# Reordering one recurrence step: summing split in two, own PSUM banks for the chains

## The edit

TensorE's order inside a step is rewritten. `running` is split: `sums(j)` (the 512-column matmul) is issued earlier or between other products, and `add_state` does the four 32-row matmuls of two groups `j` alternately. `turn_out` goes to bank 4. The scores of the two inner iterations (`b0`, `b1`) stand side by side, behind the transposes of both states, and the two input updates (`pb0`, `pb1`) get a bank and a normalisation chain each instead of one merged chain. On VectorE the query's normalisation (`qh`) moves behind `wok`; on ScalarE the eviction of the outputs (`oev`) moves behind the two widenings. Several waits go, and the memset ahead of the recurrence covers all nine widened tiles instead of one. The widenings stay on the engines where they were.

The diff, cut to its core:

```diff
...
-            def running(j, w_out):
-
-                mm = pe.matmul(bank[6 + j % 2][:], causal, kv[:, j], start=True, stop=False, skip_group_check=True)
-                rows = slice(j * NST, (j + 1) * NST)
+            def sums(j):
+
+                return pe.matmul(bank[6 + j % 2][:], causal, kv[:, j], start=True, stop=False, skip_group_check=True)
+
+            def add_state(js, w_out):
+
                 for a in range(INNER):
-                    dst = bank[6 + j % 2][:].rearrange("q (p a d) -> q p a d", p=PP, a=INNER)[:, :, a]
-                    mm = pe.matmul(dst, pick_row[rows, a], w_out[rows].rearrange("q (p d) -> q p d", p=PP),
-                                   start=False, stop=(a == INNER - 1), skip_group_check=True)
+                    for j in js:
+                        rows = slice(j * NST, (j + 1) * NST)
+                        dst = bank[6 + j % 2][:].rearrange("q (p a d) -> q p a d", p=PP, a=INNER)[:, :, a]
+                        mm = pe.matmul(dst, pick_row[rows, a], w_out[rows].rearrange("q (p d) -> q p d", p=PP),
+                                       start=False, stop=(a == INNER - 1), skip_group_check=True)
                 return mm
 
             def turn_out():
 
                 for j in range(JJ):
-                    mm = pe.transpose(bank[6][:, j * P:(j + 1) * P], o_tok[:, j], ident[:])
+                    mm = pe.transpose(bank[4][:, j * P:(j + 1) * P], o_tok[:, j], ident[:])
...
-                    pe.transpose(bank[3][:, 2 * P:3 * P], e_1, ident[:]).then_inc(mine.mark("te1"), 1)
-
+                    pe.transpose(bank[0][:, 3 * P:4 * P], e_1, ident[:]).then_inc(mine.mark("te1"), 1)
+
+                    pe.wait_ge(act.sem, act.before(c, "rv3"))
+                    pe.wait_ge(pool.sem, pool.before(c, "kv0"))
+                    sums(0)
+                    pe.wait_ge(pool.sem, pool.before(c, "kv1"))
+                    sums(1)
+                    pe.wait_ge(act.sem, act.at(c, "e2"))
+                    pe.transpose(bank[2][:, 2 * P:3 * P], e_2, ident[:]).then_inc(mine.mark("te2"), 1)
                     pe.wait_ge(pool.sem, pool.before(c, "sb3"))
-                    pe.wait_ge(act.sem, act.before(c, "rv3"))
+                    pe.wait_ge(act.sem, act.before(c, "oev"))
                     turn_out().then_inc(mine.mark("ot"), 1)
-                    pe.wait_ge(act.sem, act.at(c, "oev"))
-                    pe.wait_ge(pool.sem, pool.before(c, "kv0"))
-                    running(0, w_out_2[(i - 1) % 2]).then_inc(mine.mark("r0"), 1)
-                    pe.wait_ge(act.sem, act.at(c, "e2"))
-                    pe.transpose(bank[0][:, 3 * P:4 * P], e_2, ident[:]).then_inc(mine.mark("te2"), 1)
-                    pe.wait_ge(pool.sem, pool.before(c, "kv1"))
-                    running(1, w_out_2[(i - 1) % 2]).then_inc(mine.mark("r1"), 1)
+                    add_state((0, 1), before_last).then_inc(mine.mark("r01"), 1)
 
                     pe.wait_ge(rows_loaded[i % 2], 16 * 2 * JJ * (n * (CPR // 2) + i // 2 + 1))
                     for h in range(2):
                         pe.wait_ge(dve.sem, dve.at(c, f"xk{h}"))
-                        mm = updates(grid(bank[4][:, 0:PP * ROW17], ROW17), pb_kh, v_rows[i % 2], (2 * h, 2 * h + 1))
+                        mm = updates(grid(bank[3][:, 0:PP * ROW17], ROW17), pb_kh, v_rows[i % 2], (2 * h, 2 * h + 1))
                     mm.then_inc(mine.mark("khv"), 1)
...
                     pe.wait_ge(dve.sem, dve.at(c, "wok"))
-                    pe.transpose(bank[3][:, 0:P], w_out_k, ident[:]).then_inc(mine.mark("two"), 1)
+                    pe.transpose(bank[3][:, 3 * P:4 * P], w_out_k, ident[:]).then_inc(mine.mark("two"), 1)
+                    pe.wait_ge(dve.sem, dve.at(c, "wo1"))
+                    pe.transpose(bank[0][:, 2 * P:3 * P], w_out_1, ident[:]).then_inc(mine.mark("tw1"), 1)
+                    pe.wait_ge(act.sem, act.at(c, "rv0"))
+                    pe.wait_ge(pool.sem, pool.before(c, "kv2"))
+                    sums(2)
                     for h in range(2):
                         pe.wait_ge(dve.sem, dve.at(c, f"xo{h}"))
-                        mm = scores(grid(bank[4][:, 2 * P:3 * P], CHUNK), st_out1, v_blk[buf][:, :, :, now], (2 * h, 2 * h + 1))
+                        mm = scores(grid(bank[2][:, 2 * P:3 * P], CHUNK), st_out1, v_blk[buf][:, :, :, now], (2 * h, 2 * h + 1))
                     mm.then_inc(mine.mark("b0"), 1)
-                    pe.wait_ge(dve.sem, dve.at(c, "wo1"))
-                    pe.transpose(bank[3][:, P:2 * P], w_out_1, ident[:]).then_inc(mine.mark("tw1"), 1)
-                    pe.wait_ge(act.sem, act.at(c, "rv0"))
-                    pe.wait_ge(pool.sem, pool.before(c, "kv2"))
-                    running(2, w_out_2[(i - 1) % 2]).then_inc(mine.mark("r2"), 1)
                     for h in range(2):
                         pe.wait_ge(dve.sem, dve.at(c, f"xw{h}"))
-                        mm = scores(grid(bank[2][:, 2 * P:3 * P], CHUNK), st_out2, v_blk[buf][:, :, :, now], (2 * h, 2 * h + 1))
+                        mm = scores(grid(bank[1][:, 2 * P:3 * P], CHUNK), st_out2, v_blk[buf][:, :, :, now], (2 * h, 2 * h + 1))
                     mm.then_inc(mine.mark("b1"), 1)
                     pe.wait_ge(act.sem, act.at(c, "rv1"))
                     pe.wait_ge(pool.sem, pool.before(c, "kv3"))
-                    running(3, w_out_2[(i - 1) % 2]).then_inc(mine.mark("r3"), 1)
-
-                    for r in range(2):
-                        pe.wait_ge(act.sem, act.at(c, f"eb{r}"))
-                        pe.transpose(bank[(4, 2)[r]][:, 3 * P:4 * P], e_b[:, r], ident[:]).then_inc(mine.mark(f"tb{r}"), 1)
-                    pe.wait_ge(act.sem, act.at(c, "khc"))
-                    for r in range(2):
+                    sums(3)
+                    pe.wait_ge(act.sem, act.at(c, "eb0"))
+                    pe.transpose(bank[2][:, 3 * P:4 * P], e_b[:, 0], ident[:]).then_inc(mine.mark("tb0"), 1)
+                    pe.wait_ge(act.sem, act.at(c, "eb1"))
+                    pe.transpose(bank[1][:, 3 * P:4 * P], e_b[:, 1], ident[:]).then_inc(mine.mark("tb1"), 1)
+                    add_state((2, 3), before_last).then_inc(mine.mark("r23"), 1)
+                    for r, b in enumerate((3, 0)):
                         for h in range(2):
                             pe.wait_ge(dve.sem, dve.at(c, f"xb{r}{h}"))
-                            dst = grid(bank[5][:, r * PP * ROW17:(r + 1) * PP * ROW17], ROW17)
-                            mm = updates(dst, pb_in[r], k_rows[i % 2], (2 * h, 2 * h + 1))
+                            mm = updates(grid(bank[b][:, 0:PP * ROW17], ROW17), pb_in[r], k_rows[i % 2], (2 * h, 2 * h + 1))
                         mm.then_inc(mine.mark(f"pb{r}"), 1)
+                    pe.wait_ge(dve.sem, dve.at(c, "wi1"))
+                    pe.transpose(bank[2][:, 0:P], w_in_1, ident[:]).then_inc(mine.mark("ti1"), 1)
                     pe.wait_ge(dve.sem, dve.at(c, "wi"))
-                    if i == 0:
-                        pe.wait_ge(st_dve.sem, st_dve.at(0, "x1"))
-                    pe.transpose(bank[3][:, 3 * P:4 * P], w_in_now, ident[:]).then_inc(mine.mark("ti"), 1)
-                    pe.transpose(bank[4][:, 0:P], w_in_1, ident[:]).then_inc(mine.mark("ti1"), 1)
+                    pe.transpose(bank[1][:, 0:P], w_in_now, ident[:]).then_inc(mine.mark("ti"), 1)
...
+                    act.wait_ge(dve.sem, dve.at(c, "ksub"))
+                    act.activation(bank[1][:, 0:2 * P], e_k, ACT.Exp).then_inc(mine.mark("ek"), 1)
+                    act.wait_ge(dve.sem, dve.at(c, "xsub"))
+                    act.activation(e_2, e_2, ACT.Exp, scale=attn).then_inc(mine.mark("e2"), 1)
+                    act.wait_ge(pe.sem, pe.at(c, "te2"))
+                    spread(pb_2, bank[2][:, 2 * P:3 * P]).then_inc(mine.mark("x2"), 1)
+                    act.wait_ge(pe.sem, pe.at(c, "te1"))
+                    spread(pb_1, bank[0][:, 3 * P:4 * P]).then_inc(mine.mark("x1"), 1)
+                    act.wait_ge(dve.sem, dve.at(c, "xk1"))
+                    act.wait_ge(pool.sem, pool.before(c, "kv3"))
+                    act.activation(k_hat, bank[5][:, 0:P], ACT.Copy).then_inc(mine.mark("khc"), 1)
                     act.wait_ge(pe.sem, pe.at(c, "ot"))
                     past = (i - 2) % CPR
                     if past % CPB == 0:
                         act.wait_ge(o_stored[past // CPB], 16 * JJ * n)
                     out_cols(past // CPB, past % CPB).then_inc(mine.mark("oev"), 1)
-                    act.wait_ge(dve.sem, dve.at(c, "ksub"))
-                    act.activation(bank[1][:, 0:2 * P], e_k, ACT.Exp).then_inc(mine.mark("ek"), 1)
-                    act.wait_ge(dve.sem, dve.at(c, "xsub"))
-                    act.activation(e_2, e_2, ACT.Exp, scale=attn).then_inc(mine.mark("e2"), 1)
-                    act.wait_ge(pe.sem, pe.at(c, "te2"))
-                    act.wait_ge(pe.sem, pe.before(c, "p2v"))
```

(109 more changed lines are left out.)

31 lines of the change are left out of this document (13 added, 18 removed).

## The computation

```python
def step(carry, xs):
    W_in, W_out = carry
    q_t, k_t, v_t, lr_t = xs
    k_h = softmax(einsum('blhd,bDhd->blhD', k_t, W_in)) * lr_t[..., 1:]
    q_h = softmax(einsum('blhd,bDhd->blhD', q_t, W_in))
    qk = einsum('bqhD,bkhD->bhqk', q_h, k_h) * mask
    o_t = einsum('bqhD,bDhd->bqhd', q_h, W_out) + einsum('bhqk,bkhd->bqhd', qk, v_t)
    W_out = W_out + einsum('bnhD,bnhd->bDhd', k_h, v_t)
    for _ in range(2):
        g_out = -attn(W_in, k_t, v_t)
        g_in = -attn(W_out, v_t, k_t)
        W_in = W_in - lr_in * g_in
        W_out = W_out - lr_out * g_out
    return (W_in, W_out), o_t
```

## Where the time went without the edit

| what | before |
|---|---|
| median of three runs | 3272.44 us |
| profiled execution: its time, its span | 3277.18 us, 3275.4 us |
| TensorE busy, weight loads | 2825.2 us (86%), 1802.3 us (55%) |
| VectorE, ScalarE, GpSimd busy | 1720.1 us (53%), 1512.3 us (46%), 903.8 us (28%) |
| chain that ended last: TensorE, VectorE, ScalarE, issue | 64%, 13%, 9%, 9% |
| TensorE's granted clock, mean over the span | 0.826 |
| the same from 800 to 900 us, inside the recurrence | 0.61 |

### One profiled run, no edit

How to read it: one execution, slowest core, us unless ns; L and a number is a source line. 1 busy time by engine, 2 the same in 40 slices (tenths; PEclk the granted TensorE clock), 3 DMA queues, 4 the chain that set the end, 5 groups by cost and what they waited for, 6 DMA issues and landing times.

```text
span 3275.4 us, 89426 instructions
## 1 busy us (share of the span) xinstructions
PE 2825.2 (86%) x33209; PEld 1802.3 (55%) x33209; DVE 1720.1 (53%) x3951; ACT 1512.3 (46%) x3677; POOL 903.8 (28%) x1029
## 2 busy tenths in 40 slices
PE   6999947887888888788869999999989999999998
PEld 4444425655665656565535646556464664655556
DVE  3888834444444444444335546465564655646455
ACT  3878743233333323233225547364463635637355
POOL 0212113433333333333311313212132221323213
PEclk8999966655655565566579999999999999999999
DMA  5555571212131221211021010111101111011110
GB/s 159 154 157 163 160 158 39 55 29 56 36 68 36 50 60 29 56 36 29 9 77 39 17 56 22 52 39 53 38 15 40 39 53 39 15 44 36 53 39 14
DMA packets 386706, 189.99 MB, mean 58 GB/s; under 512 B 271664, under 2 KB 371632, under 8 KB 386224
## 3 DMA queue, kind: packets, MB, share of 16 engines
q1 hardware_dynamic: 386256, 184.01, 22.0%
HBM read 90.10 MB, written 71.30 MB: 49 GB/s over the span
## 4 chain that ended last, share of the span: by engine, by line
PE 64%; DVE 13%; ACT 9%; issue 9%; POOL 1%; DMA 1%; SPq 1%; DVEq 0%; ACTq 0%; POOLq 0%
PE psum L948 8%; PE psum L797 6%; PE psum L793 6%; PE psum L781 5%; PE psum L788 5%; PE psum L710 5%; PE psum L1029 3%; DVE arena L1592 3%; PE psum L1063 3%; PE psum L1052 3%; PE psum L987 2%; DVE arena L1659 2%; ACT arena L1385 2%; PE psum L1081 2%; PE psum L995 2%
## 5 line engine op out<-in xcount | busy, mean ns | idle before, releaser
L1233 ACT ACTIVATE arena<-psum,scan_sb 128x128 f32<-128x128 f32 x768 | 210.8, 408 | 305.4 <-PE psum L891 198.9
L1527 POOL TENSOR_TENSOR arena<-arena 128x400 f32<-128x400 f32 x256 | 218.8, 855 | 473.5 <-DVE arena L1929 473.5
L1445 POOL TENSOR_TENSOR arena<-arena 128x512 f32<-128x512 f32 x132 | 139.8, 1059 | 722.7 <-ACT arena L1250 708.5
L1659 DVE TENSOR_TENSOR arena<-psum,scan_sb 128x512 f32<-128x512 f32 x386 | 245.8, 685 | 175.1 <-PE psum L879 102.4
L1385 ACT ACTIVATE arena<-psum,arena 128x100 f32<-128x100 f32 x1024 | 268.0, 346 | 127.6 <-DVE arena L1921 127.6
L797 PEld LDWEIGHTS psum<-arena,scan_sb 32*128 32x128 f32 x1056 | 196.3, 274 | 170.2 <-issue 170.2
L793 PE MATMUL psum<-arena,scan_sb 128*128 128x512 f32 x264 | 230.7, 971 | 24.5 <-ACT arena L1239 24.4
L788 PE MATMUL psum<-arena 128*32 128x17 f32 x10240 | 197.0, 207 | 57.1 <-DVE arena L1659 22.2
L1592 DVE SCALAR_TENSOR_TENSOR arena<-psum,taps_sb,arena 128x511 f32<-128x511 f32 (+2 forms) x288 | 213.8, 747 | 61.0 <-ACT arena L1144 54.2
L781 PE MATMUL psum<-arena 128*32 128x32 f32 (+1 forms) x8192 | 190.9, 219 | 60.7 <-DVE arena L1659 43.9
L1921 DVE TENSOR_REDUCE arena<-psum 128x4 f32<-128x400 f32 x256 | 147.2, 575 | 179.0 <-PE psum L1052 177.6
(11 more groups left out here) (215 smaller groups left out, 5099.4 us busy)
## 6 DMA issues: line engine op xcount, KB each, us to landing
arena<-arena SPq DMA_DIRECT2D x144, 128.0 KB
arena<-x SPq DMA_DIRECT2D x32, 512.0 KB, 4.1
arena<-o_d SPq DMA_DIRECT2D x18, 512.0 KB, 5.8
arena<-gate_d SPq DMA_DIRECT2D x18, 512.0 KB, 6.6
v_rows_d<-arena SPq DMA_DIRECT2D x64, 136.0 KB
k_rows_d<-arena SPq DMA_DIRECT2D x64, 136.0 KB
arena<-k_rows_d SPq DMA_DIRECT2D x128, 68.0 KB, 2.1
arena<-v_rows_d SPq DMA_DIRECT2D x128, 68.0 KB, 2.1
```

The lines of the kernel that those rows point to most:

```text
L1527: pool.tensor_tensor(soft, soft, c_rec[s].unsqueeze(2).broadcast_to([P, 4, KEYS]), ALU.mult).then_inc(c_pool.mark(f"prob{s}{f}"), 1)
L1659: return dve.tensor_tensor(dst.rearrange("p (t x a) -> p t x a", x=PP, a=INNER)[:, tiles], src.rearrange("p (t a) -> p t a", a=INNER)[:, t ...
```

## A guess before measuring

The prediction took the recurrence (32 steps of 34.20 us), through TensorE's own order and few waits, to bound the kernel. Its terms gave 1.7 us plus 0.5 us overlap, 2.2 us a step, 70 us in all: 3200 us, range 3115 to 3285 us.

## Timing with the edit

Change in run time: -7.3%.

| what | before | after |
|---|---|---|
| median (four runs each) | 3276.10 us | 3034.56 us (3028.51 to 3044.11) |
| ratio to before, 95% interval | | 0.9266 [0.9236, 0.9295] |
| span of the profiled execution | 3275.4 us | 3026.7 us |
| TensorE busy | 2825.2 us | 2557.4 us |
| mean of 31 steps of the recurrence | 35.67 us | 28.18 us |

The kernel is 241.5 us faster, more than three times the forecast. A step is measured from one transpose of the input state to the next: 31 of them take 1105.8 us before (519.56 to 1625.39) and 873.6 us after (508.30 to 1381.86), so 232 of the 249 us by which the span shrank lie in the recurrence.

The account below looks back on a forecast made before the run.

Parts of the forecast that it names:

- the sum itself: Per step of the recurrence: 0.7 + 0.5 + 1.6 + 0.7 - 1.8 = 1.7 us, plus 0.5 us overlap: 2.2 us saved.
- a new wait would keep it low: Recurrence: the new 2.6 us gap keeps the clock at 1.2 GHz, costing about 2 us more than saved; slower: 0.18.
- 3110 us as the best it could do: End of the step: shorter gaps could keep the clock high for longer, putting the low end near 3110 us.
- The wait of 0.7 for the emptying of bank 6: TensorE's 0.69 us wait for ScalarE to empty bank 6 goes, since the transposes now have bank 4.
- The wait for the normalisation ahead of the input state's transpose: The 1.89 us wait for both updates' merged normalisation: first half runs beside the second update, about 0.5 us less.
- The alternating additions: State additions alternating between two row groups cost a quarter less per column: 1.6 us saved on 6.4 us a step.
- The wait of 0.7 ahead of the first input update: TensorE's 0.7 us wait for the widening ahead of the first update is covered by the additions.
- The wait ahead of the second output state's transpose: That transpose, now ahead of the first scores, waits 2.41 plus some 0.2 us; about 1.8 us come on top.
- Overlap that the forecast couldn't place: Some 0.5 us a step of overlap without a stated place, added to the 1.7 us sum.

## Afterwards

### Why the forecast of 3200 us was wrong

The main cause of the outcome is TensorE's clock. A step went from 35.67 to 28.18 us; some 3 to 4 us of that are the changed work and order, and the rest, about half of it or a little more, came with the granted clock, which rose from 0.59 to 0.75 in the recurrence. That the clock alone can do as much is shown by the kernel before with nine unused matmuls a step put into TensorE's waits: 3130.75 against 3281.97 us, 18 of 31 steps at the full clock and 28.0 us long on average, where the same order takes 38.1 us at the low clock. What the work and the order are worth is shown at the full clock: with filled waits the old order takes 28.0 us, the changed one 24.3 us a step, 3.7 us x 32 = 118 of the 241 us. The split is an estimate: it takes the added matmuls to cost both orders the same, and at a lower clock the same saving in work is worth more (2.07 us for a halved set of additions against 1.15).

The step that failed is the sum itself: the forecast added up durations at the clock that the kernel before happened to have, 2.2 us a step. It put the clock's own term at nothing, which was worth about 4 us a step, and let the clock in only as a risk, mainly to the slow side (a new wait would keep it low, 3335 us), with 3110 us as the best it could do. The clock rose, although that new wait came as foreseen, and the time fell to 3034.56 us. In the trace of before there was enough to weigh it otherwise: the same 630 instructions of a step took 30.1, 33.7, 34.2 or 38.1 us, and the clock differed (0.78, 0.65, 0.60, 0.50) while the busy time of VectorE and ScalarE was the same (15.9 and 11.1 us). A kernel whose step varies by 8 us with the clock has more at stake there than in a sum of 2.2 us.

Term by term, in microseconds a step:

- The wait of 0.7 for the emptying of bank 6 is gone, as forecast.
- The wait for the normalisation ahead of the input state's transpose was to shrink by 0.5. It shrank from 1.89 to 0.76, 22.1 / 32 = 0.7 on average, so by 1.1 to 1.2, twice the forecast.
- The alternating additions were to save a quarter, 1.6 in all. They cost half: sixteen instructions took 1.16 us at the high and 2.08 us at the low clock, where eight had taken 1.15 and 2.07. By those rows the saving is 1.15 + 2.07 = 3.2 at the mixed clock and 2.3 at the full one; 2.1 was measured there, with filled waits. The estimate had been taken from a later stage whose alternating matmuls carry 64 rows. The Trainium skill, "TensorE: Matmul & The Clock Gate", Part 3: Packing small matmuls, says that matmuls on 32-row tiles in distinct row groups run concurrently; the trace agrees, 1.16 us for twice the work of 1.15 us.
- The wait of 0.7 ahead of the first input update is covered by the additions, as forecast: in the timeline of a changed step the additions run from 1016.57 us and the update follows at 1018.58.
- The wait ahead of the second output state's transpose was put at 2.6, of which 1.8 on top of old idle time. It is 2.5 in every step, so this term was right. With the first scores put back ahead of it the kernel took 2991.70 us, 1.3 a step less.
- Missed: TensorE waits 1.0 a step in the updates for ScalarE's widenings (4.23 us), where it had waited 0.5 (14.7 / 32). The shorter additions are not needed for that: with only the waits filled, the order and the additions as before and the clock at 0.85, the same wait was 31.2 / 32 = 1.0. A faster TensorE reaches ScalarE's limit earlier.
- Overlap that the forecast couldn't place, 0.5: no run separates it.

At an equal clock all this makes 3 to 3.7 us, against 2.2 forecast. That error is worth 26 to 48 us; the rest of the 165 us between forecast and result is put down to the clock. TensorE's idle time in sum even grew, from 6.4 to 6.9 us a step: the forecast counted waits that go, and the gain came as busy time.

The two halves of the change overlap for two reasons. The alternation alone brought the kernel to 3116.45 us, the new order without it to 3086.93 us, both to 3034.56 us: 165 and 195 us less than the kernel before beside them, and 241 us together. By an estimate, some 50 of the 119 us between 360 and 241 are work that both save, as the new order puts two groups' additions next to each other and sixteen such instructions then took 1.71 us at the high and 3.09 us at the low clock even without alternating, against 2.30 and 4.14 for two separate sets. The rest is put down to the clock, which each half by itself had already brought to 0.72 and 0.73 and the second raised only by 0.02 to 0.03; that is argued and was not tested by itself.

What stays open is by what the clock rose. TensorE's busy share fell while the clock rose (573.80 to 526.07 us of the 700 us from 600 on; 573.27 us with the waits of the kernel before filled). The length of the waits alone doesn't explain it either: with the old waits of 1.89 and 0.69 us in place the alternation raised it, and the changed kernel has a longer single wait, 2.50 us. What is shown is that filling the waits raises it (0.59 to 0.85, 0.72 to 0.90, 0.75 to 0.92), that both halves of the change do, and how long it stays. By stretches of one microsecond between 600 and 1300 us, the kernel before stayed low for up to 106 us on end, over two and a half steps, and high for 11 us at most; the changed one stayed low for 24 us at most, less than one step, and high for up to 21 us. Whether the places of the waits in the shorter step did that, or the alternating additions, was not separated.

### What to carry to other kernels

Before adding up durations, cut the trace into the loop's iterations and set the length of each beside its granted clock: if the same instructions take clearly different times, as here 30.1 and 38.1 us, the clock can be the largest term, and the forecast needs a value for both of its levels. A cheap test of what it is worth is to fill TensorE's waits with matmuls that nobody reads; here it took 151 us off the old kernel and 73 us off the new one. Small matmuls from different groups of 32 rows were worth alternating here, and when two chains are put side by side, TensorE should still have something to do while the second one is computed.

### What the runs showed of the hardware that was not expected

- Added work made the kernel faster: 288 more matmuls, 151 us less. The Trainium skill, "TensorE: Matmul & The Clock Gate", Part 1, puts it that "activity releases the throttle"; the runs agree in that the clock went from 0.59 to 0.85 with the added matmuls.
- In 28 of the 31 steps of the kernel before no wait was longer than 1.90 us (in the other three up to 3.78 us), and yet the granted clock was 0.59 from 600 to 1300 us, so 1.2 GHz for most of it, with TensorE busy 82% of the time (573.80 of 700 us).
- Four 32-row matmuls of one group after four of another took 3.09 us, the same eight alternating 2.08 us, both at a granted clock of 0.50: the order of independent matmuls alone is worth a third.
